# Narrower TensorE tiles in a second attention, and its operands copied piece by piece

## What was changed

Looks and scores of the second attention are cut from one matmul of 128 columns into four of 32. The turned row takes the last 32 partitions (96 to 127) instead of partitions 0 to 96, so its stationary operand is a broadcast column, as in the first attention, and the zeroed buffer for it goes away. TensorE's loop over three blocks of a group is written out. The copies of a coming group are issued one per two key chunks (`PACED = 2`) instead of all at one point, and the copy of 12 value chunks is cut into four of 3 chunks each; these two hold for both attentions.

```diff
-    narrow = 64 if own_sum else P
+    narrow = 64 if own_sum else 32
...
+    PACED = 2
...
-        shifts = sb("shifts", [P, hp * TPB, 1 if own_sum else shift + 1], BF16)
+        shifts = sb("shifts", [P, hp * TPB], BF16)
...
             else:
-                nc.gpsimd.memset(shifts[:], 0.0).then_inc(prepared, 1)
-                pool.wait_ge(prepared, 1)
                 nc.gpsimd.memset(kst[shift:shift + 1, :, :, last_stack, :], 1.0).then_inc(ones_set, 1)
...
             with sp.Fori(0, groups // 2 - 1) as i:
                 for par in range(2):
-                    sp.wait_ge(values_done, i * (2 * BLOCKS * KCH) + (BLOCKS * (par + 1) + 1) * KCH)
-                    start(sp, group_copies(i * 2 + 2 + par, par), stacked[par])
+                    for d, copy in enumerate(group_copies(i * 2 + 2 + par, par)):
+                        sp.wait_ge(values_done, i * (2 * BLOCKS * KCH) + (BLOCKS * (par + 1) + 1) * KCH + PACED * d)
+                        start(sp, [copy], stacked[par])
...
                     for m0 in range(0, P, narrow):
-                        query = bass.ds(b * BLK + t * P, P) if narrow == P else slice(b * BLK + t * P + m0, b * BLK + t * P + m0 + narrow)
-                        ins = nc.tensor.matmul(ps[m0:m0 + narrow, bank, 0:PIECE], qst[0:p1_rows, par, j, 0, query],
+                        query = b * BLK + t * P + m0
+                        ins = nc.tensor.matmul(ps[m0:m0 + narrow, bank, 0:PIECE], qst[0:p1_rows, par, j, 0, query:query + narrow],
                                                kst[0:p1_rows, par, j, 0, at:at + PIECE], start=True, stop=True)
...
                     for t in range(TPB):
-                        if own_sum:
-                            ins = nc.tensor.matmul(ps[shift:P, bank, t * P:(t + 1) * P],
-                                                   shifts[:, i * TPB + t, :].to_broadcast([P, P - shift]), mem.identb[:], start=True, stop=True)
-                        else:
-                            ins = nc.tensor.matmul(ps[0:shift + 1, bank, t * P:(t + 1) * P],
-                                                   shifts[:, i * TPB + t, :], mem.identb[:], start=True, stop=True)
+                        ins = nc.tensor.matmul(ps[shift:P, bank, t * P:(t + 1) * P],
+                                               shifts[:, i * TPB + t:i * TPB + t + 1].to_broadcast([P, P - shift]), mem.identb[:], start=True, stop=True)
...
-                    if narrow == P:
-                        with pe.Fori(0, BLOCKS - 1) as b:
-                            whole_block(par, b, par, b + 1, g * BLOCKS + b)
-                    else:
-                        for b in range(BLOCKS - 1):
-                            whole_block(par, b, par, b + 1, g * BLOCKS + b)
+                    for b in range(BLOCKS - 1):
+                        whole_block(par, b, par, b + 1, g * BLOCKS + b)
...
         def value_copies(vst, values, g, par, last_head=None):
+            whole = [(vst[:, par, c:c + 3, :], values[c:c + 3, :, cols].rearrange("c p n -> p c n")) for c in range(0, KCH - 1, 3)]
...
-            return [(vst[:, par, 0:KCH - 1, :], values[0:KCH - 1, :, cols].rearrange("c p n -> p c n")),
-                    (vst[0:n, par, KCH - 1, :], values[KCH - 1, 0:n, cols])]
+            return whole + [(vst[0:n, par, KCH - 1, :], values[KCH - 1, 0:n, cols])]
```

More of the change, by code:

```diff
@@ L818, in _ @@
                 nc.gpsimd.memset(outs[:], 1.0).then_inc(prepared, 1)
-                pool.wait_ge(prepared, 2)
+                pool.wait_ge(prepared, 1)
                 nc.gpsimd.memset(mem.w1[:], 0.0).then_inc(mem.w1_zeroed, 1)
@@ L992, in _ @@
             pe.wait_ge(ones_set, 1)
-            pe.wait_ge(prepared, 4 if own_sum else 2)
+            pe.wait_ge(prepared, 4 if own_sum else 1)
             for st in range(AHEAD):
@@ L1025, in reduce_look @@
                     dve.wait_ge(look_reduced, m * UNITS + k + 1)
-                    nc.vector.tensor_reduce(shifts[:, j * TPB:(j + 1) * TPB, 0 if own_sum else shift:1 if own_sum else shift + 1], peaks[:, j * TPB:(j + 1) * TPB],
+                    nc.vector.tensor_reduce(shifts[:, j * TPB:(j + 1) * TPB], peaks[:, j * TPB:(j + 1) * TPB],
                                             AX.X, ALU.max, negate=True).then_inc(shifts_ready, 1)
@@ L1068, in _ @@
             dve.sem_inc(out_copied, 1)
-            dve.wait_ge(prepared, 1)
             for k in range(UNITS):
@@ L1908, in value_copies @@
             n = CTX - (KCH - 1) * P
+            whole = [(vst[:, par, c:c + 3, :], values[c:c + 3, :, cols].rearrange("c p n -> p c n")) for c in range(0, KCH - 1, 3)]
             if last_head is not None:
                 n = ORG - (KCH - 1) * P
-                return [(vst[:, par, 0:KCH - 1, :], values[0:KCH - 1, :, cols].rearrange("c p n -> p c n"))] + [
+                return whole + [
                     (vst[64 * j:64 * j + n, par, KCH - 1, last_head * j:last_head * (j + 1)],
                      values[KCH - 1, 0:n, bass.ds(g * P + last_head * j, last_head)]) for j in range(2)]
-            return [(vst[:, par, 0:KCH - 1, :], values[0:KCH - 1, :, cols].rearrange("c p n -> p c n")),
-                    (vst[0:n, par, KCH - 1, :], values[KCH - 1, 0:n, cols])]
+            return whole + [(vst[0:n, par, KCH - 1, :], values[KCH - 1, 0:n, cols])]
         def copies0(qst, kst, vst, g, par, width):
```

## What the kernel has to compute

```python
x = x + L0_xattn(layernorm(x), ctx)      # first: 16 heads of 64, 1597 keys (+ 4 keys apart)
x = x + L0_ffn(layernorm(x))
x = x + L1_xattn(layernorm(x), ctx)      # second: 16 heads of 16, 1601 keys
x = x + L1_ffn(layernorm(x))

# L1_xattn
q = (x @ Wq + bq).reshape(B, N, 16, 16)
k = (y @ Wk + bk).reshape(B, M, 16, 16)
v = (y @ Wv + bv).reshape(B, M, 16, 16)
attn = softmax(einsum('bnhd,bmhd->bhnm', q, k) / sqrt(16))
out = einsum('bhnm,bmhd->bnhd', attn, v)
```

## Where the time went without the edit

| what | value |
|---|---|
| measured time, median of 3 | 2617.88 us |
| the profiled execution's own time | 2616.06 us |
| its span in the profile | 2614.2 us, mean granted clock 0.94 |
| TensorE busy over the span | 2313.7 us (89%) |
| VectorE busy over the span | 1953.0 us (75%) |
| ScalarE busy over the span | 1141.9 us (44%) |
| TensorE, VectorE, ScalarE busy in 2000 to 2100 us (second attention) | 98.25, 83.19, 68.78 us of 100, clock 1.00 |
| TensorE, VectorE, ScalarE busy in 1900 to 2000 us (second attention) | 89.04, 74.54, 60.36 us of 100, clock 0.93 |
| TensorE, VectorE, ScalarE busy in 300 to 600 us (first attention) | 280.91, 262.59, 140.62 us of 300, clock 0.98 |

### Profiler output for the unedited kernel

How to read it: one execution, slowest core, us unless ns; L and a number is a source line. 1 busy time by engine, 2 the same in 40 slices (tenths; PEclk the granted TensorE clock), 3 DMA queues, 4 the chain that set the end, 5 groups by cost and what they waited for, 6 DMA issues and landing times. The chain is left out here.

```text
span 2614.2 us, 43563 instructions
## 1 busy us (share of the span) xinstructions
PE 2313.7 (89%) x14266; PEld 1122.5 (43%) x14266; DVE 1953.0 (75%) x3309; ACT 1141.9 (44%) x1312; POOL 648.9 (25%) x329
## 2 busy tenths in 40 slices
PE   7997899999999999999989956999989999998907
PEld 4463444444444444444466631333333333355405
DVE  5635798888888888888825756888877888854583
ACT  2121444444444444444411111666666666612551
POOL 0001344444444444444411102000000000050240
PEclk9998999999999999999989975999999999998958
DMA  5423202020202020200010009004012000010000
GB/s 185 162 77 81 45 1 57 1 57 1 56 1 57 1 57 1 56 1 1 1 37 13 13 13 141 1 0 57 0 18 40 0 1 0 1 36 1 0 0 33
DMA packets 58669, 85.22 MB, mean 33 GB/s; under 512 B 8284, under 2 KB 41410, under 8 KB 58532
## 3 DMA queue, kind: packets, MB, share of 16 engines
q1 hardware_dynamic: 53178, 76.45, 12.4%
q10 hardware_dynamic: 5354, 6.74, 1.5%
HBM read 46.50 MB, written 24.09 MB: 27 GB/s over the span
## 5 line engine op out<-in xcount | busy, mean ns | idle before, releaser
L1022 DVE TENSOR_REDUCE a_peaks<-ps 128x1 f32<-128x400 f32 (+1 forms) x2144 | 1111.9, 569 | 237.7 <-PE ps L880 221.9
L1112 ACT ACTIVATE a_probs<-ps 128x1024 f32<-128x1024 f32 x802 | 798.8, 1022 | 693.4 <-PE ps L925 607.9
L880 PE MATMUL ps<-a_kst,a_qst 128*64 128x400 bf16 (+1 forms) x3200 | 725.7, 348 | 112.6 <-DVE a_peaks L1022 62.1
L925 PE MATMUL ps<-a_qst,a_kst 128*64 128x512 bf16 (+5 forms) x3914 | 756.1, 386 | 8.9 <-DMA a_vst<-values 5.3
L938 PE MATMUL ps<-a_probs,a_vst 128*64 128x512 f32 (+2 forms) x3328 | 670.3, 606 | 0.0
L880 PEld LDWEIGHTS ps<-a_kst,a_qst 128*64 128x64 bf16 (+2 forms) x3200 | 238.6, 107 | 622.8 <-DVE a_peaks L1022 347.6
L925 PEld LDWEIGHTS ps<-a_qst,a_kst 128*64 128x64 bf16 (+3 forms) x3914 | 276.3, 109 | 250.5 <-issue 58.5
L789 POOL TENSOR_TENSOR a_sums<-a_sums,a_probs 128x1024 f32<-128x1024 f32 x128 | 314.7, 2459 | 246.2 <-ACT a_probs L1112 246.2
L938 PEld LDWEIGHTS ps<-a_probs,a_vst 128*64 128x64 f32 (+2 forms) x3328 | 165.2, 123 | 132.4 <-issue 84.8
L826 POOL TENSOR_TENSOR attn<-a_outs,a_spread_sums 128x512 f32 x16 | 20.2, 1264 | 685.9 <-ACT a_spread_sums L1122 685.9
L789 DVE TENSOR_TENSOR a_sums<-a_sums,a_probs 128x1024 f32<-128x1024 f32 x128 | 189.2, 1478 | 0.8 <-ACT a_probs L1112 0.8
(11 more groups left out here) (255 smaller groups left out, 1967.1 us busy)
## 6 DMA issues: line engine op xcount, KB each, us to landing
a_qst<-qs_attn SPq DMA_DIRECT2D x44, 256.0 KB
a_vst<-values SPq DMA_DIRECT2D x12, 768.0 KB
a_kst<-keys SPq DMA_DIRECT2D x36, 200.0 KB
keys<-ks SPq DMA_DIRECT2D x8, 800.0 KB, 3.4
values<-vs SPq DMA_DIRECT2D x12, 512.0 KB, 2.6
a_qst<-queries SPq DMA_DIRECT2D x18, 256.0 KB
values<-vc SPq DMA_DIRECT2D x12, 256.0 KB, 2.0
queries<-f_qc SPq DMA_DIRECT2D x24, 128.0 KB, 2.0
```

What stands on the lines that cost most here:

```text
L880: ins = nc.tensor.matmul(ps[m0:m0 + narrow, bank, 0:PIECE], qst[0:p1_rows, par, j, 0, query], kst[0:p1_rows, par, j, 0, at:at + PIECE], st ...
L925: ins = nc.tensor.matmul(ps[m0:m1, S_BANKS + 2 * (st % 2) + q, :], kst[0:rows, par, j, stack, c * P + m0:c * P + m1], qst[0:rows, par, j, ...
L1022: nc.vector.tensor_reduce(peaks[:, j * TPB + t, quarter:quarter + 1], ps[:, bank, 0:PIECE], AX.X, ALU.max).then_inc(look_reduced, 1)
L1112: nc.scalar.activation(probs[0:k, st % ring], ps[0:k, S_BANKS + 2 * (st % 2):S_BANKS + 2 * (st % 2) + 2, :], ACT.Exp, scale=scale).then_in ...
```

## Timing with the edit

Faster: a run takes 2.2% less time than it did.

| | before | after |
|---|---|---|
| measured time, median of 4 | 2619.20 us (2617.54 to 2624.43) | 2561.77 us (2558.94 to 2563.78) |
| the profiled execution's own time | 2616.06 us | 2562.99 us |
| its span, mean granted clock | 2614.2 us, 0.940 | 2560.8 us, 0.938 |

The ratio is 0.9777, 95% interval 0.9759 to 0.9795: faster by 54 to 63 us.

A forecast was written before the change was run, and what follows sets the result against it. The prediction took TensorE to bound the second attention. From 2618 us it took 50 for changes of width and 5 for the written-out loop and spread copies, giving 2563 us, with 2540 to 2597 in 8 of 10 cases.

The forecast's parts named there:

- Changes of width: Second attention, TensorE: the two ends of a values group cost about 0.24 us; 13 groups, 16 blocks: 50 us to gain.
- Four narrow matmuls in place of one keep up: Second attention, TensorE: a look becomes four side-by-side pairs of weight load and matmul in 0.17 us, 43 ns a pair.
- The slow case of the forecast: Narrow pairs issue at 60 ns: looks lose 4.5 us a block, 52 scores 1.4; about 2660 us; slower given 0.10.
- VectorE takes back some 5 us: Second attention: VectorE, within some 10% of TensorE's new 37 us a block, may cost 5 us in PSUM bank waits.
- Written-out loop and spread copies give about 5 us: They give about as much as VectorE's 5 us, mostly where TensorE idled around 1950 us; nothing counted in the first attention.

## Review

### Why the time came out as predicted, and which of its terms did not

The main cause is the one that was forecast. Before, every group of value matmuls in 32-column tiles stood between looks and scores in 128-column tiles, and each change of width delayed the next matmul's start. With all in 32 columns a group and its handovers lose 0.23 us less (the group 1.00 to 0.87 us from start to start, the two looks ahead of it 0.44 to 0.34 us), 13 times a block, and a block went from 40.56 to 37.64 us. Two runs show it: the changed kernel with tiles of 128 columns put back has blocks of 40.49 us and takes 2608 us instead of 2562, and with the scores alone put back to 128 columns, which makes more changes of width, it has blocks of 44.9 us and takes 2680 us, more than the 2618 us of before. The Trainium skill, in "TensorEngine Tiling (Array Packing)", section "Key Properties", states that changing the tiling mode drains TensorE; the traces agree, with 0.22 to 0.23 us for a change and back.

**Changes of width, forecast at 50 us.** Between the copies of two finished blocks out of PSUM the 14 ordinary blocks gave 2.94 us each; over 16 blocks that is 47 us net, after what VectorE takes back. The 13 groups alone make 13 x 0.23 = 3.0 us a block. The term was right in mechanism and close in size.

**Four narrow matmuls in place of one keep up.** This held: a look of four matmuls takes 0.17 us from start to start, 43 ns for a weight load and its matmul. The slow case of the forecast, 60 ns each and 2660 us, did not come. Its price was also a little high: a score takes 0.22 us from start to start, so 52 of them at 0.24 us would lose 1.0 us a block and not the 1.4 of the forecast.

**VectorE takes back some 5 us.** What VectorE costs the changed kernel is measured: with its maximum taken over half of the columns a block takes 36.43 us instead of 37.64, so 1.2 us a block or 19 us over 16 blocks. VectorE, busy 85% of a block before and 90% after, runs its 64 maxima nearly back to back, at about 0.52 us each. But TensorE waited for it before the change too. These are the waits of TensorE for a maximum over the second attention (1640 to 2290 us of each trace; us in total, times, longest), before:

```profile
PE ps L880 <- DVE a_peaks L1022: 6.5, 26, 0.3
```

and after:

```profile
PE ps L880 <- DVE a_peaks L1014: 5.6, 14, 0.4
```

So the 19 us are not what the change let VectorE take back. An estimate of that: the 13 groups save 3.0 us a block, the spread of the sums (from the score ahead of it to the look behind it 1.33 to 1.09 us) 0.2, the transposes of the sums lose 0.1 (0.49 to 0.59 us), and the block gained 2.9. That leaves some 0.2 us a block, about 3 us over 16 blocks. No run measures it by itself, since halving the maximum in the kernel before was not tried; nothing speaks against the forecast 5 us.

**Written-out loop and spread copies give about 5 us.** This step failed twice. The forecast's text let it cancel VectorE's 5 us, but its sum took it off and left VectorE's out. And the spread copies were priced as a small gain where TensorE had idled before, around 1950 us. In the kernel of before they are about that: paced and in pieces, with nothing else changed, they give 7.6 us (ratio 0.9971, 0.9955 to 0.9986), of which its blocks and the boundary show 5.5. The loop written out and nothing else gives 3.7 us (0.9986, 0.9974 to 0.9998), of which they show only 0.5. In the changed kernel the spread copies protect the gain of the tiles: with all copies at one point and in one piece again it takes 2591 us (0.9911, 0.9888 to 0.9935), half of the gain gone, and two blocks are held up by 13 and 17 us: the one in which the first group of copies runs, where the kernel of before had lost nothing, and the one behind the jump back of TensorE's outer loop, where the next group of copies runs. In that first one TensorE idles for 8.8 us without a wait that the profile shows, all 16 DMA engines are full, and the queue that brings instructions has no packet in the 9.7 us before and one in the 9.2 us around the idling, where the changed kernel gets five in 36 us. TensorE's next matmul starts 1.6 us after that one packet has landed. Narrow tiles mean 16.4 matmuls a us instead of 6.7, so instructions are used up 2.4 times as fast. The kernel of before with the loop written out but wide tiles passes the same copies without loss (40.5 us for that block), and the changed kernel with the copies spread has no such gap there (37.7 us). So it takes the narrow tiles and the full DMA engines together. That the instructions are what is missing is read from the trace; the fetch itself was not isolated. The executions with the copies at one point spread from 2585 to 2596 us, and only the profiled one, 2587 us, can be accounted for.

Set beside the forecast of 50 and 5 us, the traces have 47 us in the blocks and some 7 us more at the boundary block, the one behind the jump back of TensorE's outer loop (53.66 to 43.92 us, 9.7 less, of which 2.9 are an ordinary block's). The sum left out what VectorE takes back, a few us, and priced the loop and the copies at 5 us, where the changed kernel with only its tiles put back to 128 columns is 9 us faster than the kernel before. These two errors are of about one size and met. That the time came out within 2 us of 2563 is therefore in part luck; that it came near is not, since the 47 us were forecast from the right cause.

### What to carry to other kernels

Keep one width of tiles through a stage: count the changes between widths, and price each from the gaps between starts on TensorE's timeline, since busy shares hid them here (98% busy before and after). When an edit multiplies an engine's instructions, look at who else uses the DMA engines in the same microseconds, and try to spread large copies before blaming the tiles; a gap on TensorE that waits for nothing, under full DMA engines, is the sign. Check next what the second engine will allow: with VectorE 90% busy, TensorE lost 1.2 us a block to it here. And read the same wait in the kernel before, ahead of counting it as taken back: here the waits that the profile lists were there already (6.5 us before, 5.6 after).

### What was not expected of the hardware

Instructions arrive as DMA packets, beside the data: in the largest of their queues 174 packets, 2.85 MB over the changed kernel, 16.4 KB each. With all copies at one point the DMA engines were full for 27 us, and TensorE stood idle for 8.8 us in the middle of a written-out block. The Trainium skill, in "Runtime: NRT & Kernel Launch", section "Instruction fetch mechanics", states that instructions come in blocks of 16 KiB by a queue of their own and that the cost is "mostly hidden"; the size agrees with the 16.4 KB here. The cost was hidden in the changed kernel's ordinary blocks, and on the reading above it was not while the DMA engines were full. The same section states that a taken branch can force a fetch and stall; the jump back of TensorE's outer loop agrees, with 4.0 us of idling after the change, the copies paced.

After such a gap TensorE is slow for some microseconds as well. Around the block behind the jump back of TensorE's outer loop, busy time by engine (stretch, its length, PE, PEld, DVE, ACT and POOL busy with counts, granted clock, DMA share, GB/s), before:

```profile
1945.00:1955.00 10.00, 6.53 (x44) 1.99 (x43) 4.58 (x10) 5.33 (x6) 0.00 (x0) 0.98 0.31 48
1955.00:1965.00 10.00, 3.24 (x11) 1.62 (x10) 2.38 (x5) 1.02 (x1) 0.00 (x0) 0.50 1.04 122
1965.00:1975.00 10.00, 10.00 (x78) 3.83 (x80) 6.55 (x15) 5.47 (x7) 1.26 (x1) 0.84 1.05 118
```

and after:

```profile
1930.00:1940.00 10.00, 7.86 (x88) 3.43 (x92) 5.08 (x10) 3.07 (x3) 0.00 (x0) 0.66 0.07 10
1940.00:1950.00 10.00, 10.00 (x192) 5.00 (x184) 8.93 (x19) 7.63 (x9) 1.27 (x1) 1.00 0.17 43
```

Before, two gaps of 3.5 and 6.8 us brought the granted clock to 0.50, which is 1.2 GHz, and it was still 0.84 in the stretch behind them; of the 13.1 us that this block lost against the others, 10.2 are the gaps and 2.9 what lies around them. After, one gap of 4.0 us costs 6.3 us in all.
